# An additive edge mask by indirect DMAs into a DRAM table instead of products with coded one-hot tiles, in a two-layer graph network

**Trace summary.** The page is one execution under the profiler, slowest core; times in us unless marked ns, Lnnn a source line. Parts: engine busy times, 40 slices in busy tenths (PEclk is TensorE's granted clock), DMA queues, the critical chain, the costliest instruction groups (busy, mean ns, idle before and its releaser), DMA issues. The chain is left out here.

```text
span 798.6 us, 11507 instructions
## 1 busy us (share of the span) xinstructions
PE 775.6 (97%) x4270; PEld 685.8 (86%) x4270; DVE 583.9 (73%) x1234; ACT 387.0 (48%) x800; POOL 48.2 (6%) x88
## 2 busy tenths in 40 slices
PE   5999999999999999999998899999999999999998
PEld 5888878889999999998875488888888879999886
DVE  7988888646644798997688968889886676674341
ACT  5222113344533676765767646574683342454220
POOL 3000000000000000001102211000002020000000
PEclk9999999999999999999999999999999999999999
DMA  5522114433334333319975349224134245334331
GB/s 190 185 81 78 56 56 138 137 118 106 106 125 129 103 100 97 95 55 319 269 244 129 132 121 261 96 89 158 53 124 128 72 113 138 133 133 158 126 125 39
DMA packets 28775, 102.17 MB, mean 128 GB/s; under 512 B 3736, under 2 KB 3864, under 8 KB 28464
## 3 DMA queue, kind: packets, MB, share of 16 engines
q1 hardware_dynamic: 24784, 86.76, 32.3%
q0 software_dynamic: 3936, 14.68, 8.4%
HBM read 91.99 MB, written 1.57 MB: 117 GB/s over the span
## 5 line engine op out<-in xcount | busy, mean ns | idle before, releaser
L1200 DVE TENSOR_TENSOR w_lo<-raw,w_hi 128x1024 fp32r<-128x1024 f32 x140 | 169.9, 1222 | 65.1 <-ACT w_hi L910 64.7
L910 ACT ACTIVATE w_hi<-raw 128x1024 fp32r<-128x1024 f32 x140 | 147.3, 1057 | 105.7 <-PE bank L1984 79.6
L1932 PE MATMUL bank<-xn1T,w_hi 128*128 128x384 f32 x416 | 106.8, 337 | 0.0
L1984 PE MATMUL bank<-w_hi,xn3T 128*128 128x512 f32 x288 | 92.0, 393 | 0.0
L1932 PEld LDWEIGHTS bank<-xn1T,w_hi 128*128 128x128 f32 x416 | 74.2, 188 | 0.9 <-issue 0.3
L1932 PE MATMUL bank<-xn1T,w_lo 128*128 128x384 f32 x208 | 69.6, 335 | 0.0
L1984 PEld LDWEIGHTS bank<-w_hi,xn3T 128*128 128x128 f32 x288 | 54.1, 188 | 11.0
L1932 PE MATMUL bank<-xn4T,w_hi 128*128 128x384 f32 x240 | 61.1, 335 | 0.0
L1984 PE MATMUL bank<-w_lo,xn3T 128*128 128x512 f32 x144 | 56.0, 389 | 0.0
L1932 PEld LDWEIGHTS bank<-xn4T,w_hi 128*128 128x128 f32 x240 | 43.2, 188 | 0.0
L1932 PE MATMUL bank<-xn4T,w_lo 128*128 128x384 f32 x120 | 40.1, 335 | 0.0
(11 more groups left out here) (363 smaller groups left out, 1712.0 us busy)
## 6 DMA issues: line engine op xcount, KB each, us to landing
raw<-weights SPq DMA_DIRECT2D x140, 512.0 KB, 3.3
row_sb<-rows SPq DMA_DIRECT2D x6, 512.0 KB, 5.6
kcat<-kcat POOLq DMA_DIRECT2D x16, 192.0 KB, 2.9
base<-rows POOLq DMA_DIRECT2D x6, 512.0 KB, 13.8
w2r<-w_in SPq DMA_DIRECT2D x1, 2048.0 KB, 10.5
w1r<-w_in POOLq DMA_DIRECT2D x1, 2048.0 KB, 9.7
x_sb<-x_in SPq DMA_DIRECT2D x3, 512.0 KB, 4.9
row_sb<-rows SPq DMA_DIRECT2D x6, 256.0 KB, 4.8
```

The source lines that it names most:

```text
L910: act.activation(w_hi[:, u % RING], raw[:, u % RAW], ACT.Copy).then_inc(hi_split, 1)
L1200: dve.tensor_tensor(w_lo[:, u % RING], raw[:, u % RAW], f(w_hi[:, u % RING]), ALU.subtract).then_inc(unit_split, 1)
L1932: last = pe.matmul(out_of(pr)[:, 0:N], w[pa][:, slot, k * P:(k + 1) * P], TT[src][:, pb, k], start=(k == 0 and m == 0), stop=(k == KD - 1 ...
L1984: last = pe.matmul(out_of(pr)[:], tile[:, pa, k, ts], w[pb][:, at_, j * HALF:(j + 1) * HALF], start=(kk == 0 and j == 0 and m == 0 and nam ...
```

**Starting point.**

| | before |
|---|---|
| median of three runs | 799.48 us (799.28 to 799.86) |
| the profiled execution, its own time | 800.38 us |
| its span | 798.6 us |
| granted TensorE clock | 0.998 |
| busy: TensorE / weight loads / VectorE / ScalarE / GpSimd | 97% / 86% / 73% / 48% / 6% |
| products with one-hot tiles (L1847, L1849) | first at 24.4 us, last at 106.5 us, 144 of each |
| 40 to 100 us: TensorE and VectorE busy | 60.0 and 52.0 of 60 us |
| TensorE's waits between 20 and 260 us, all | 0.6 us, for the decoding (L1386) |
| products for the degrees (L1885) | from 119.5 us |
| first maximum of scores with the mask (L1558) | 262.1 us |
| DMA: share of 16 engines, mean rate | 41%, 128 GB/s |

**Task.**

```python
def _build_mask(edge_index, edge_type, edge_type_weights, dtype):
    src, dst = (edge_index[0], edge_index[1])
    w = jax.nn.softplus(edge_type_weights)                  # 4 types
    mask = jnp.full((N, N), -jnp.inf, dtype=dtype)
    mask = mask.at[src, dst].set(w[edge_type - 1])
    diag = jnp.diagonal(mask); idx = jnp.arange(N)
    return mask.at[idx, idx].set(jnp.where(jnp.isneginf(diag), w[3], diag))

q, k, v = x @ wq.T + bq, x @ wk.T + bk, x @ wv.T + bv       # units q1, k1, v1 of the kernel
q2, k2, v2 = ...                                            # a second projection, 16 heads of 64
scores = einsum('hnd,hmd->hnm', q2, k2) * scale + mask[None]
attn = softmax(scores, axis=-1)
...
# beside it: a linear-attention mixer, an FFN with quantised weights, and in layer 2
# a graph convolution that uses the number of edges of each (src, dst) pair
```

**Modification.** A table of 384 x 384 values in DRAM is filled with the "no edge" value by one DMA. Then 51 indirect DMAs on GpSimd's queue each write 128 values of 4 bytes: three for the diagonal, and one for each chunk of 128 edges. Each waits until the one before has landed. An edge that a later one of its chunk overwrites is sent to a row behind the table. Three plus sixteen of them stand in the first four graph steps, 32 behind the step "degree"; then the table is loaded into `mask`. The step "degree" moves from behind the third unit of v2 to behind the first of mv, and "norm" behind the third of mv. The third one-hot tile, its product, the decoding and the four mask steps go; the counts stay. The units v1 and mk take four PSUM banks in turn instead of one.

```diff
+EARLY = 4
-    run("v2", 0, 3)
-    steps.append(("degree",))
-    run("v2", 3, 4)
-    steps.append(("norm",))
+    run("v2", 0, 4)
     for k in range(NTYPE):
         run("v2", 4 + k, 5 + k)
-        steps.append(("mask", k))
-    run("mv", 0, 4)
+    run("mv", 0, 1)
+    steps.append(("degree",))
+    run("mv", 1, 3)
+    steps.append(("norm",))
+    run("mv", 3, 4)
...
-                    product(f"{name}.{i}", 0 if (name, i) == ("v1", 0) else 6, u)
+                    product(f"{name}.{i}", (0, 6, 1, 2)[i % 4], u)
...
# GpSimd
+            def scatter(n, src):
+                pool.indirect_dma_start(table[:, :], bass.IndirectOffsetOnAxis(ap=place[:, n:n + 1].bitcast(U32), axis=0),
+                                        src, None).then_inc(scattered, 16)
+            def scatter_group(q):
+                pool.wait_ge(placed, q + 1)
+                for c in range(4 * q, 4 * q + 4):
+                    pool.wait_ge(scattered, 16 * (NT + c))
+                    scatter(c, value[:, c:c + 1])
...
+            link(pool.memset(mask[:], 8 * NO_EDGE))
+            pool.dma_start(table_tiles, mask[:]).then_inc(table_clear, 16)
             for s in STEPS:
+                if s == ("edges", 0):
+                    pool.wait_ge(table_clear, 16)
+                    pool.wait_ge(w8_ready, 1)
+                    pool.wait_ge(consts, 7)
+                    for t in range(NT):
+                        scatter(EC + t, w8[:, 2, NTYPE - 1:NTYPE])
+                    pool.wait_ge(valued, 1)
+                if s[0] == "edges" and s[1] < EARLY:
+                    scatter_group(s[1])
...
                 if s[0] == "degree":
                     wait_emptied(pool, "degree")
                     pool.tensor_tensor(dis[:, 1], dis[:, 0], minus_half[:, 0:NT], ALU.pow).then_inc(dis_ready, 1)
+                    for q in range(EARLY, GROUPS):
+                        scatter_group(q)
+                    pool.wait_ge(scattered, 16 * (NT + EC))
+                    pool.dma_start(mask[:], table_tiles).then_inc(mask_ready, 16)
...
# VectorE, for each group of four chunks
-                link(dve.scalar_tensor_tensor(value[:, sl], dead[:, sl], 0.0, power[:, sl].bitcast(F32),
-                                              ALU.is_equal, ALU.mult))
+                link(dve.tensor_scalar(spare[:, sl], dead[:, sl], 0.0, beyond[:], ALU.is_gt, ALU.mult))
+                dve.tensor_tensor(place[:, sl], spare[:, sl], flat[:, sl], ALU.max).then_inc(placed, 1)
...
-                    dve.tensor_scalar(onehot[:, c % 8, 2], node[:], edge_f[:, 1, c:c + 1], value[:, c:c + 1],
                                       ALU.is_equal, ALU.mult).then_inc(onehots, 1)
...
# the weights of the types are made two steps earlier, and each edge gets its value (8 small operations)
+                        link(dve.tensor_scalar(value[:], cls[:], 0.0, w8[:, 2, 0:1], ALU.is_equal, ALU.mult))
+                        for k in range(1, NTYPE):
+                            link(dve.tensor_scalar(chosen[:], cls[:], float(k), w8[:, 2, k:k + 1], ALU.is_equal, ALU.mult))
+                            ins = dve.tensor_tensor(value[:], value[:], chosen[:], ALU.add)
...
-                if s == ("graph", GROUPS - 1):
...                                                  (decoding of last_edge, and the mask steps, go)
...
                     if h == 0:
-                        dve.wait_ge(mask_ready, 1)
+                        dve.wait_ge(mask_ready, 16)
...
# TensorE
-                            pe.matmul(bank[t][:, 0:N], ident_b[:], diag[:, (2 - t) * P:(2 - t) * P + N], start=True, stop=False)
...
-                            a = pe.matmul(bank[t][:, 0:N], src, onehot[:, c % 8, 2], start=False, stop=(c == EC - 1))
```

More of the change, by code:

```diff
@@ L335, in plan_banks @@
                 for t in range(NT):
-                    product(f"last_edge.{t}", t)
                     product(f"count.{t}", 3 + t)
@@ L461, in gps_kernel @@
         cls = at("cls", [P, EC], F32, R2 + 2.5)
-        power = at("power", [P, EC], I32, R2 + 2.75)
         dead = at("dead", [P, EC], F32, R2 + 3)
-        value = at("value", [P, EC], F32, R2 + 3.25)
-        chunk_no = at("chunk_no", [P, EC], I32, R2 + 3.5)
+        flat = at("flat", [P, EC], F32, R2 + 2.75)
+        spare = at("spare", [P, EC], F32, R2 + 3.25)
+        beyond = at("beyond", [P, 1], F32, R2 + 3.5)
+        beyond_i = at("beyond_i", [P, 1], I32, R2 + 3.53125)
+        chosen = at("chosen", [P, EC], F32, R2 + 8)
         upper = at("upper", [P, EC], F32, R2 + 3.75)
@@ L473, in gps_kernel @@
         node = at("node", [P, N], F16, R2 + 7)
-        diag = at("diag", [P, 5 * P], BF16, R2 + 8)
         key_part = at("key_part", [P, 2, EC], F16, R2 + 9.25)
-        edge_cls = at("edge_cls", [P, NT, N], I32, R3 + 2)
-        no_edge = at("no_edge", [P, NT, N], F32, R3 + 6.5)
-        picked = at("picked", [P, 2, NT, N], F32, R3 + 11)
         v2f = at("v2f", [P, NT, D], F32, AT + 18)
@@ L576, in gps_kernel @@
         power_in = at("power_in", [P, NT], F32, SMALL + 3)
+        place = at("place", [P, EC + NT], I32, SMALL + 3.75)
+        value = at("value", [P, EC], F32, SMALL + 4)
+        table = nc.dram_tensor("edge_table", (N * N + P, 1), F32, kind="Internal").ap()
+        table_tiles = table[0:N * N].rearrange("(t p m) o -> p t (m o)", p=P, m=N)
         bank = [ctx.enter_context(nc.psum_tensor(f"bank{b}", [P, 512], F32)) for b in range(8)]
@@ L599, in gps_kernel @@
         mask_ready = sem("mask_ready")
+        table_clear, placed, valued, scattered = (sem(n) for n in ("table_clear", "placed", "valued", "scattered"))
         ln_stats, ln_rstd, nat_ready = sem("ln_stats"), sem("ln_rstd"), sem("nat_ready")
@@ L790, in _ @@
             pool.tensor_copy(node[:], node_i[:]).then_inc(consts, 1)
-            pool.iota(chunk_no[:], pattern=[[4, EC]], base=32, channel_multiplier=0).then_inc(consts, 1)
-            link(pool.memset(diag[:], 0.0))
-            pool.tensor_scalar(diag[:, 2 * P:3 * P], ident[:], 2.0 ** -96, None, ALU.mult).then_inc(consts, 1)
+            link(pool.iota(beyond_i[:], pattern=[[1, 1]], base=N * N, channel_multiplier=1))
+            pool.tensor_copy(beyond[:], beyond_i[:]).then_inc(consts, 1)
+            for t in range(NT):
+                ins = pool.iota(place[:, EC + t:EC + t + 1], pattern=[[1, 1]], base=t * P * (N + 1), channel_multiplier=N + 1)
+            ins.then_inc(consts, 1)
             def power(dst, src, scale, n):
@@ L950, in _ @@
                 kind = s[0]
-                if s == ("graph", 1):
+                if s == ("edges", 0):
                     act.wait_ge(w8_neg, 1)
                     act.activation(w8[:, 1], w8[:, 0], ACT.Exp).then_inc(w8_exp, 1)
-                if s == ("graph", 2):
+                if s == ("graph", 0):
                     act.wait_ge(w8_one, 1)
@@ L1008, in _ @@
                             if name == "mv":
-                                act.wait_ge(mask_ready, 1)
+                                act.wait_ge(counted, NT)
                                 hi_part(mvn[:, 0, t], out_of(pr)[:], pr)
@@ L1335, in edge_group @@
                     dve.tensor_scalar(onehot[:, c % 8, 1, 0:FOLD], node[:, 0:FOLD], folded[:, c:c + 1], digit[:, c:c + 1],
-                                      ALU.is_equal, ALU.mult)
-                    dve.tensor_scalar(onehot[:, c % 8, 2], node[:], edge_f[:, 1, c:c + 1], value[:, c:c + 1],
                                       ALU.is_equal, ALU.mult).then_inc(onehots, 1)
@@ L1358, in _ @@
             dead_edges(0, 0, 1)
-            link(dve.tensor_tensor(cls[:], cls[:], chunk_no[:], ALU.add))
+            note(dve.scalar_tensor_tensor(flat[:], edge_f[:, 0], float(N), edge_f[:, 1], ALU.mult, ALU.add))
             layer_norm(x_sb, xn1, NT - 1)
-            note(dve.tensor_scalar(power[:], cls[:], 8388608.0, None, ALU.mult))
             dead_edges(0, 1, 4)
@@ L1366, in _ @@
                 if kind == "edges":
-                    edge_group(s[1])
-                if kind == "graph":
                     if s[1] == 0:
@@ L1372, in _ @@
                         dve.tensor_tensor(w8[:, 0], tiny_sb[:, 0:4], w8[:, 2], ALU.min).then_inc(w8_neg, 1)
-                    if s[1] == 2:
+                    edge_group(s[1])
+                if kind == "graph":
+                    if s[1] == 0:
                         dve.wait_ge(w8_exp, 1)
                         dve.tensor_scalar(w8[:, 1], w8[:, 1], 1.0, None, ALU.add).then_inc(w8_one, 1)
-                    if s[1] == 3:
+                    if s[1] == 1:
                         dve.wait_ge(w8_ln, 1)
@@ L1380, in _ @@
                         dve.tensor_scalar(w8[:, 2], w8[:, 2], 8.0, None, ALU.mult).then_inc(w8_ready, 1)
-                if s == ("graph", GROUPS - 1):
[L1382 to L1387, removed]
+                        dve.wait_ge(w8_ready, 1)
+                        link(dve.tensor_scalar(value[:], cls[:], 0.0, w8[:, 2, 0:1], ALU.is_equal, ALU.mult))
```

(11 more changed lines are left out.)

**Estimate beforehand.** TensorE was taken to bound the graph-step stage, VectorE to set its pace after the change; a 16 us gain there, with the DMA chain narrowly hidden, gave 784 us, between 776 and 812.

**Effect.** The edit saved 1.7% of the run time.

The changed kernel takes 785.98 us, the median of four runs (785.60 to 787.28), against 799.38 us before (799.14 to 799.86): a ratio of 0.983, with a 95% interval of 0.982 to 0.985, or 13.4 us.

The account below looks back on a forecast made before the run.

Parts of the forecast that it names:

- The products' pace: Graph steps, TensorE: 144 mask products removed at 0.16 us each, worth 23 us if VectorE keeps up.
- VectorE's saving: Graph steps: 48 one-hot writes gone, some 15 us net, small operations added, about 3 us; VectorE then sets the pace.
- between VectorE's 12 and TensorE's 23: Graph steps: the stage's gain put at 16 us, between the two engines' savings.
- The decoding and the mask steps: VectorE work where TensorE waits only 0.6 us for it; removal worth about nothing.
- The chain's pace: Serial indirect DMAs on GpSimd's queue: estimated 3.4 us a link; 32 late links take 109 us.
- its start: Chain's late part: starts after "degree", near 127 us, and ends at 236 us.
- The chain stays hidden, narrowly: Before the first scores: chain ends at 236 us and the table load just fits, so neither delays the kernel.
- The deadline: First scores, by which chain and table load must finish: expected to move from 262 to about 246 us.
- The load: Load of the table into the mask after the chain: some 3 us, just fitting before the first scores.
- The total: Whole kernel: 784 us, between 776 and 812; chance 0.62 of faster by over 0.2%.
- The way to a slower kernel: Links of 4.4 us end near 268 us; engines stall about 25 us at first scores: 809 us; slower: 0.32.

**Why the prediction was right in its total, and wrong in several terms.**

The main cause of the 13.4 us is that 144 products for the mask left TensorE, 0.16 us of pace each, together with 48 one-hot writes that left VectorE: the graph steps take 62.6 us instead of 82.8. About 6 us of it were given back at the first scores, where GpSimd's chain of indirect DMAs ended late for the copies of k behind it.

**The products' pace, right.** Forecast was 144 x 0.16 = 23 us for TensorE; its busy time in the stretch fell by 82.77 - 60.05 = 22.7 us.

**VectorE's saving, right; what it is worth, mis-sized.** Forecast was a loss of 12 us net for VectorE, and VectorE as the engine that sets the pace afterwards; its busy time fell from 72.81 to 60.34 us, by 12.5, and TensorE now waits for it, a little over 2 us. But the gain was put at 16 us, "between VectorE's 12 and TensorE's 23". That is the step that failed: VectorE's saving was in effect taken off the length of the stretch, 82.8 us, while VectorE had needed only 72.8 of it and had stood idle for 10. With the forecast's own savings the needs would have been 82.8 - 23 = 59.8 us for TensorE and 72.8 - 12 = 60.8 for VectorE, and the larger of them puts the gain near 22 us. Measured were needs of 60.1 and 60.3 us and some 2 us of waits: 62.6 us, a gain of 20. That VectorE's need counts as soon as TensorE's has fallen was shown by taking the products out and leaving VectorE's writes in: the stretch then takes 72.5 us, VectorE's need of 70.5 and 2 us, and the kernel 793.5 us. With both out, and without any chain, it takes 63.3 us, and the kernel 782.0.

**The decoding and the mask steps, put at about nothing.** They were judged by TensorE's wait for the decoding before, 0.6 us. The kernel that keeps them, without products and writes, waits 1.4 us for it, and is 2.6 us slower than the changed kernel without its links for edges (782.0 against 779.5 us). The two differ in the PSUM banks and the moved steps as well; what of the 2.6 us belongs to which is open.

**The chain's pace, right; its start, by luck.** Forecast were 3.4 us a link, an early part that ends near 100 us, a late one from 127 to 236 us. It took 3.41 us a link, ended its early part near 102 us, and ran from 127.5 to 236.6 us. But the products for the degrees, put near 127 us, start at 123.2, because the graph steps had gained more, and the first link follows 4.3 us behind them, which the forecast left out: the two cancel. The 3.4 us were an estimate, and the four traces with the chain have 3.38 to 3.60 us a link. The Trainium skill, "DMA: Bandwidth & Descriptors", section "Anatomy of one DMA — SWDGE (gpsimd) path", puts the fixed cost of a DMA from GpSimd at about 2.0 us, most of it the receipt of the write. Here the quickest link landed 2.1 us after issue, which agrees; the median of the 48 links for edges was 3.0 us, 1 us more.

**"The chain stays hidden, narrowly", wrong.** It was compared with the moment at which VectorE needs the mask. The first to wait was TensorE, for copies of k: the scores need each half of k also in the other half of the partitions, GpSimd issues these copies from the same queue, and the forecast did not look at them. They stood behind the chain's last link and behind the load of the table, 576 KB, and landed up to 6.9 us after issue, 3.3 at most before. The deadline itself came earlier than forecast, 240.3 us and not 246, since the graph steps had gained more. That cost 4.5 us of waiting and 1.5 us more for twelve products, which ran right behind the wait at a granted clock of 0.53, close to the lower level of 1.2 GHz. The load, put at some 3 us, landed in 5.4, so that the mask too came later than the forecast had it. Two runs show that it is the chain's end: with four links fewer behind the degrees the wait and the low clock are gone, at 779.1 us; with four more the wait is 15.7 us, at 798.0 us. With no links for edges at all the kernel takes 779.5 us, so that links that end in time cost nothing that was measured.

**The total.** Forecast were 784 us, measured 786.0. That they are so close is luck: a gain in the stage that was 4 us too small and a loss of 6 us that was left out all but cancel. The way to a slower kernel that the forecast named was links of 4.4 us and VectorE waiting some 25 us for the mask at the first scores. No run had such links; that a late end of the chain is waited for there nearly in full was shown by the four more links, with a wait of 15.7 us and nearly all of the gain gone, but it was TensorE that waited, for the copies of k.

**What to carry to other kernels.**

When two engines share a stage, write down each one's need (busy time without its idle time), take each saving off its own need, and expect the larger of the new needs plus the few microseconds of waits. A serial chain on a queue has a deadline not only at its consumer but at everything that the same queue issues behind it: list those, and leave more room than one run of the chain shows, since 3.41 and 3.57 us a link were both seen here in the same 32 links, 5 us at the end. Order within the queue counts too: put the small copies that are needed first ahead of the large load. With that order the median was 781.3 us instead of 786.0, though one execution of five, with a late chain, took 787.4.

**What was not expected of the hardware.**

An indirect DMA of 128 values of 4 bytes keeps GpSimd for 0.97 us (median), but some for up to 2.06 us; landing varies from 2.1 to 5.8 us in the changed kernel. The long ones are not shown to come from VectorE's load: of those above 1.3 us the changed kernel has 5 among the 16 early links, with VectorE busy for 60.3 of 62.6 us in the graph steps, and 3 among the 32 late ones, but with the load of the table behind the copies there were 1 and 8. And the chain's work does not show on the other side: VectorE's busy time in the graph steps is 60.34 us with the links and 60.23 us without them.

Two copies of 192 KB in one queue landed in 5.1 to 6.9 us where a load of 576 KB was issued right ahead of them, and in 2.5 to 3.3 us where it was not, with or without a load of weights beside them.
